# Last convolution of a four-layer block on groups of twelve units, with one buffer of turned samples, one output buffer and a gather ring of five

## The chip, the cores and the metric

The kernel runs on one core of a Trainium2 chip. The metric is the device time in microseconds of one execution; a kernel's time is the median of its runs.

## The reference, cut to what matters

The input x is 4 images of 32 channels and 96 x 96 pixels. Four residual layers follow one another, each on a group-normalised x (one group per channel): windowed attention with a halo, an LSTM along the image's width, a deformable 3 x 3 convolution, and a small orthogonal block transform. The change is in the third one:

```python
offset = conv2d(x, p_w, p_b, 1, 1)
m = sigmoid(conv2d(x, m_w, m_b, 1, 1))
...
x_off = g_lt * gather(qx_lt, qy_lt) + g_rb * gather(qx_rb, qy_rb) \
      + g_lb * gather(qx_lt, qy_rb) + g_rt * gather(qx_rb, qy_lt)
x_off = x_off * m
...
return conv2d(x_off, conv_w, None, stride=KS, padding=0)
```

For each pixel and each of nine taps, four neighbours of a position that the data decide are gathered, weighted and added up; the last convolution takes the nine samples of 32 channels of each pixel to 32 outputs.

## The kernel before, in words

The partitions of x are 4 bands of rows (J) times 32 channels. A band has 24 rows (R). Five instruction streams are written by hand, one for each engine, with semaphores between them; nothing is reordered.

The order of the large stages is the same in all streams: attention of images 0 and 1, LSTM of both, `prepare(0)`, attention(2), `prepare(1)`, attention(3), LSTM of 2 and 3, `prepare(2)`, some free points, `transform(0)`, `transform(1)`, `prepare(3)`, free points, `transform(2)`, free points, `transform(3)`. `prepare` builds the table of an image in DRAM and the indices and weights of its samples (offset convolution L1613 on TensorE, `pixel_math` on VectorE, chunks of 24 units).

The gathered work runs beside the other stages. A unit is 32 columns of one row in all four bands; an image has 72 units (24 rows of three), all images 288. For a unit:

- GpSimd issues nine gathers (L575, one for each tap) into the buffer `got` of its slot in a ring of RING = 6. Before, it waits for `reduced`, which says that the unit RING before has been read.
- VectorE multiplies by the weights (L875), adds the two halves into `red` (L877, signals `reduced`), adds again into `samp` (L880), and transposes 32 x 32 blocks into `turned` (L884, signals `samp_turned`).

Three units (GUNITS, 96 columns) make a group. TensorE's `convolve` takes a group: nine products (L1312), one for each tap, float32, each in two passes, so 18 rows in the trace; the last one signals `convolved`. `turned` has two buffers, and the first unit of group k waits on VectorE for group k - 2 to be convolved. Two groups (ADDS) share one of two outputs in bank 0 of PSUM, and when both are there VectorE's `add_rows` adds them to x (L890), signals `rows_added` and records statistics (L866) for the last layer's norm. TensorE waits for `rows_added` of all pairs before, ahead of the first group of a pair.

Where all this stands in the streams is set by points: places in every stage's loops at which VectorE (`point()`, L894) works off units until DUE says enough, and then additions that are due (ADD_AT), and TensorE (L1315) the convolutions that are due (CONVOLVE_AT). `due_units` (L122) gives the units due at each of 695 points: 47 by the end of attention(2), 55 after `prepare(1)`, 101 after attention(3), 130 after the LSTM, 138 after `prepare(2)`, and from there about one at a point. `convolution_points` (L141) puts a convolution two points after its last unit's point.

Other lines named further on: L956 is the row maximum of the attention's scores, L1391 and L1405 their products, L1422 the product with v, L1353 the values, L658 the exponentials, L1518 to L1520 the LSTM's input products, L1531 its recurrence, L1639 and L1648 the products of `transform`, L1261 its addition.

Of the kernel before, what the change touches and what calls it, by code (L numbers as in the profile page):

```python
# [9 lines left out]
ALU = mybir.AluOpType  # L10
# [51 lines left out]
GUNITS = NCOL  # L62
NGRP = UNITS // GUNITS
GN = GUNITS * BLK
ADDS = 2
NADD = NGRP // ADDS
SLOTS2 = 4
RING = 6
# [72 lines left out]
def convolution_points(due):  # L141

    convolve_at, add_at = [], []
    for k in range(B * NGRP):
        at = first_point(due, GUNITS * (k + 1)) + 2
        if k % ADDS == 0 and k:
            at = max(at, add_at[-1] + 1)
        convolve_at.append(at)
        if k % ADDS == ADDS - 1:
            add_at.append(at + 2)  # L150
    return convolve_at, add_at
# [13 lines left out]
def network(nc, x_in, l0, l1, l2, l3, out):  # L165
# [12 lines left out]
    with ctx:  # L178
# [30 lines left out]
        stats = sb("stats", [P, 2, 4, 6 * NADD])  # L209
# [5 lines left out]
        turned = sb("turned", [P, 2, NTAP, GN])  # L215
# [64 lines left out]
        out_ps = [bank[0][:, ADDS * GN * i:ADDS * GN * (i + 1)] for i in range(2)]  # L280
        mean_ps = bank[0][:, 2 * ADDS * GN:2 * ADDS * GN + 1]
        var_ps = bank[0][:, 2 * ADDS * GN + 1:2 * ADDS * GN + 2]
# [553 lines left out]
        def _(dve):  # L836
# [32 lines left out]
            def unit(uu):  # L869
# [12 lines left out]
                if i == 0:  # L882
                    wait(dve, convolved, k - 1)
                dve.transpose(turned[:, k % 2, :, BLK * i:BLK * (i + 1)], samp[:, :, :]).then_inc(samp_turned, 1)  # L884

            def add_rows(n):
                p, k = n // NADD, n % NADD
                dve.wait_ge(convolved, ADDS * (n + 1))
                rows = image(p)[:, ADDS * k:ADDS * (k + 1), :].rearrange("p h w -> p (h w)")
                dve.tensor_tensor(rows, out_ps[n % 2], rows, ALU.add).then_inc(rows_added, 1)  # L890
                dve.wait_ge(rows_added, n + 1)
                record(p, 3, k, rows)

            def point():  # L894
# [7 lines left out]
                while adds_done < B * NADD and ADD_AT[adds_done] <= i:  # L902
                    add_rows(adds_done)
                    adds_done += 1
# [348 lines left out]
            def transform(p):  # L1253
# [10 lines left out]
                combine(p, 3, NADD)  # L1264
# [26 lines left out]
        def _(pe):  # L1291
# [13 lines left out]
            def convolve(k):  # L1305
                n = k // ADDS
                pe.wait_ge(samp_turned, GUNITS * (k + 1))
                if k % ADDS == 0:
                    wait(pe, rows_added, n)
                at = GN * (k % ADDS)  # L1310
                for tap in range(NTAP):
                    mm = pe.matmul(out_ps[n % 2][:, at:at + GN], wout[:, tap, :], turned[:, k % 2, tap, :], start=(tap == 0), stop=(tap == NTAP - 1))  # L1312
# [449 lines left out]
```

## Time and profile before

| | us |
|---|---|
| median of 3 runs | 5197.14 |
| lowest and highest | 5180.39 and 5198.05 |
| profiled execution | 5187.82 |
| its span | 5185.7 |

| engine | busy, us | share of the span | instructions |
|---|---|---|---|
| TensorE, products | 2282.9 | 44% | 17800 |
| TensorE, weight loads | 1737.0 | 33% | 17800 |
| VectorE | 2085.4 | 40% | 3941 |
| ScalarE | 955.1 | 18% | 2070 |
| GpSimd | 2590.6 | 50% | 2614 |

In the rows below PE is TensorE, PEld its weight loads, DVE VectorE, ACT ScalarE, POOL GpSimd and SP the queue of SyncE. A row's time is from its dispatch; of a product the end is modelled. The idle time before an instruction is put down to a releaser: an instruction whose signal it waited for; "issue" is time in which the engine waited for nothing that the profile shows; "remote" (in the chain: another core or an unknown queue) is a signal for which the profile has no sender.

### The profile page before, as it was taken

The page shows a single profiled execution, that of the slowest core. Times are in us where ns is not written, and L with a number is a line of the kernel's source. Part 1 is how long each engine was busy: PE and PEld are TensorE (multiplying, and loading weights), DVE is VectorE, ACT ScalarE, POOL GpSimd, SP SyncE. Part 2 cuts the span into 40 slices and gives each one's busy share as a digit, 9 for nine tenths or more (in the row PEclk, how much of TensorE's full clock was granted, in tenths as well). Part 3 has the DMA queues.
Part 4 walks back from the last instruction along what each step waited for, and adds up shares of the span by engine and source line. Part 5 has one row for each costly group of instructions (what it writes and reads, how often), then busy time and mean ns, then how long its engine had stood idle before and what let it go on. Part 6 is the DMA issues. An engine that isn't in the chain of part 4 may idle for free.

```text
span 5185.7 us, 48495 instructions
## 1 busy us (share of the span) xinstructions
PE 2282.9 (44%) x17800; PEld 1737.0 (33%) x17800; DVE 2085.4 (40%) x3941; ACT 955.1 (18%) x2070; POOL 2590.6 (50%) x2614
## 2 busy tenths in 40 slices
PE   5878788555544445544356666223112100200102
PEld 4656688343333334333234444122011100100101
DVE  4757555444434353444344444414323212321322
ACT  3545444222111112211122222001000000000000
POOL 1000000455556646555634445657776776677574
PEclk9969899756556655656577787556555555555555
DMA  5535200243322233333121112113111111111111
GB/s 183 158 116 159 68 7 1 82 141 95 92 83 57 90 102 93 91 86 91 46 78 42 32 32 90 43 56 98 51 48 40 51 51 42 49 51 50 37 53 40
DMA packets 192240, 373.08 MB, mean 72 GB/s; under 512 B 58990, under 2 KB 88942, under 8 KB 191998
## 3 DMA queue, kind: packets, MB, share of 16 engines
q1 hardware_dynamic: 106676, 197.94, 12.4%
q0 software_dynamic: 82944, 170.04, 12.3%
q8 instruction: 142, 2.33, 0.2%
q10 hardware_dynamic: 2384, 2.00, 0.1%
q14 instruction: 94, 0.77, 0.0%
HBM read 264.55 MB, written 104.33 MB: 71 GB/s over the span
## 4 chain that ended last, share of the span: by engine, by line
another core or an unknown queue 27%; PE 22%; DVE 14%; issue 14%; POOL 13%; ACT 3%; DMA 1%; SPq 0%; DVEq 0%; POOLq 0%; ACTq 0%
POOL got L575 13%; DVE got L875 3%; PE gates L1531 2%; PE gates L1502 2%; PE bank L1312 2%; PE bank L1422 2%; PE bank L1613 2%; DVE mx L956 2%; PE gates L1391 1%; DVE red L877 1%; PE bank L1361 1%; PE gates L1405 1%; DVE samp L880 1%; PE bank L1368 1%
## 5 line engine op out<-in xcount | busy, mean ns | idle before, releaser
L575 POOL DMA_INDIRECT got<-sample_table,index x2592 | 2577.1, 994 | 2519.3 <-DVE index L1241 917.8
L1312 PE MATMUL bank<-turned,wout 128*128 128x96 f32 x1728 | 361.3, 385 | 1461.5 <-DVE x L890 682.3
L1312 PEld LDWEIGHTS bank<-turned,wout 128*128 128x128 f32 x1728 | 338.0, 294 | 1491.1 <-issue 767.1
L875 DVE TENSOR_TENSOR got<-got,weight 128x1152 f32<-128x1152 f32 x288 | 387.4, 1345 | 395.2 <-DMA got<-sample_table,index 394.8
L956 DVE TENSOR_REDUCE mx<-gates 128x2 f32<-128x392 f32 x576 | 298.7, 556 | 574.7 <-remote 312.9
L884 DVE STREAM_TRANSPOSE turned<-samp 128x288 f32<-128x288 f32 x288 | 137.8, 478 | 756.8 <-remote 721.3
L1422 PE MATMUL bank<-pt,v 98*18 98x128 f32 x4608 | 265.4, 333 | 204.2 <-issue 182.8
L658 ACT ACTIVATE pt<-gates 98x512 f32<-98x512 f32 x384 | 219.2, 594 | 507.3 <-remote 228.9
L598 ACT ACTIVATE std<-bank,eps 128x1 f32<-128x1 f32 x16 | 4.2, 261 | 1361.2 <-PE bank L1302 1345.2
L1391 PE MATMUL gates<-kst,qst 96*128 96x196 bf16 x1152 | 204.3, 300 | 106.7 <-DVE mx L956 56.5
L1531 PE MATMUL gates<-hist,whh 128*128 128x192 f32 x760 | 192.5, 410 | 123.9 <-DVE hist L1148 106.5
L1422 PEld LDWEIGHTS bank<-pt,v 98*18 98x18 f32 x4608 | 128.6, 111 | 288.1 <-issue 259.8
L877 DVE TENSOR_TENSOR red<-got 128x576 f32<-128x576 f32 x288 | 218.4, 758 | 12.8 <-DVE got L875 2.7
L1502 PE MATMUL gates<-hist,whh 128*128 128x96 f32 x1520 | 206.7, 282 | 37.2 <-DVE hist L1157 37.1
L1531 PEld LDWEIGHTS gates<-hist,whh 128*128 128x128 f32 x760 | 165.7, 244 | 147.8 <-DVE hist L1148 123.3
L1405 PE MATMUL gates<-qst,kst 98*98 98x128 bf16 x1536 | 180.2, 258 | 65.8 <-issue 57.5
L1502 PEld LDWEIGHTS gates<-hist,whh 128*128 128x128 f32 x1520 | 185.8, 193 | 53.3 <-DVE hist L1157 48.0
L1405 PEld LDWEIGHTS gates<-qst,kst 98*98 98x98 bf16 x1536 | 149.2, 157 | 77.8 <-issue 65.3
L1391 PEld LDWEIGHTS gates<-kst,qst 96*128 96x128 bf16 x1152 | 101.1, 113 | 210.6 <-issue 115.2
L658 ACT ACTIVATE pt<-bank 98x512 f32<-98x512 f32 x192 | 114.1, 594 | 284.0 <-remote 208.1
L1361 PE MATMUL bank<-osb,hrows 128*32 128x192 f32 x1536 | 127.7, 423 | 83.5 <-issue 71.8
L1613 PE MATMUL bank<-near,cw 128*128 128x384 f32 x432 | 155.2, 515 | 16.4 <-issue 14.6
(150 smaller groups left out, 3585.9 us busy)
## 6 DMA issues: line engine op xcount, KB each, us to landing
kst<-k_parts SPq DMA_DIRECT2D x96, 441.0 KB
got<-sample_table,index POOLq DMA_INDIRECT x2592
qst<-q_parts SPq DMA_DIRECT2D x96, 288.0 KB
k_parts<-kp SPq DMA_DIRECT2D x24, 882.0 KB
k_parts<-kp SPq DMA_DIRECT2D x24, 588.0 KB
q_parts<-qp SPq DMA_DIRECT2D x24, 576.0 KB
sample_table<-tab SPq DMA_DIRECT2D x8, 1568.0 KB
q_parts<-qp SPq DMA_DIRECT2D x24, 384.0 KB
```

What stands on the lines that cost most here:

```text
L575: pool.indirect_dma_start(out=got[:, uu % RING, n, :], out_offset=None, in_=tables[p], in_offset=bass.IndirectOffsetOnAxis(ap=at, axis=0)) ...
L658: act.activation(pt[:, n % PSLOTS].rearrange("p a c n -> p (a c n)"), st_ps[n % SLOTS][0:HKEYS, :], ACT.Exp).then_inc(exp_done, 1)
L875: dve.tensor_tensor(corners, corners, w, ALU.mult).then_inc(weighted, 1)
L877: dve.tensor_tensor(red[:, :, :], got[:, slot, :, 0:2 * C], got[:, slot, :, 2 * C:4 * C], ALU.add).then_inc(reduced, 1)
L956: dve.tensor_reduce(mx[:, U % 2, j // 3, 2 * (j % 3):2 * (j % 3) + 2], s_ps[j % 2][:, 0:2 * KEYS].rearrange("p (k n) -> p k n", n=KEYS), A ...
L1312: mm = pe.matmul(out_ps[n % 2][:, at:at + GN], wout[:, tap, :], turned[:, k % 2, tap, :], start=(tap == 0), stop=(tap == NTAP - 1))
L1391: mm = pe.matmul(s_ps[j % 2][:, KEYS * k:KEYS * (k + 1)], qst[0:ROWS, U % KR, j // 3, blk].rearrange("p s q -> p (s q)"), kst[0:ROWS, U % ...
L1405: mm = pe.matmul(st_ps[n % SLOTS][0:HKEYS, at:at + P], kst[0:ROWS + 2, U % KR, pair, blk, HKEYS * chunk:HKEYS * (chunk + 1)], qst[0:ROWS + ...
L1422: mm = pe.matmul(pv_ps[at:at + 2 * (D + 1), 2 * QS * s:2 * QS * (s + 1)], v[:, G % 2, 2 * (2 * s + k) + chunk, j, 2 * pair:2 * pair + 2, : ...
L1502: mm = pe.matmul(gate(a, n)[:, h:h + W], whh[:, w], hist[:, a, (t - 1) % HIST, :], start=False, stop=True, skip_group_check=True)
L1531: mm = pe.matmul(gates_all[:, at:at + 2 * W], whh[:, HID * g:HID * (g + 1)], hist[:, :, (t - 1) % HIST, :], start=False, stop=True, skip_g ...
L1613: mm = pe.matmul(off_ps[half][:, 0:CH // 2 * BLK], cw[:, tap, :], near[:, top:top + MROWS // 2, tap % 3:tap % 3 + W], start=(tap == 0), st ...
```

## The change

A group becomes twelve units, four rows of three: 384 columns. An image has 6 groups instead of 24. `turned` becomes one buffer of four rows by nine taps by 96 columns, and `convolve` multiplies each tap's weights with all four rows in one instruction. There is one output of 384 columns, added and recorded once per group. The first unit of a group waits for the convolution of the group just before it; the convolution waits for the addition of the group just before it. A convolution stands one point after its last unit's point (before: two), and the addition at the later of one point further and the point of the fifth unit after the group. The ring of gather buffers has five slots instead of six.

```diff
-GUNITS = NCOL
+GROWS = 4
+GUNITS = GROWS * NCOL
 NGRP = UNITS // GUNITS
 GN = GUNITS * BLK
-ADDS = 2
-NADD = NGRP // ADDS
+ADD_LAG = 5
 SLOTS2 = 4
-RING = 6
+RING = 5
...
     for k in range(B * NGRP):
-        at = first_point(due, GUNITS * (k + 1)) + 2
-        if k % ADDS == 0 and k:
-            at = max(at, add_at[-1] + 1)
+        at = first_point(due, GUNITS * (k + 1)) + 1
+        if k >= 1:
+            at = max(at, add_at[k - 1] + 1)
         convolve_at.append(at)
-        if k % ADDS == ADDS - 1:
-            add_at.append(at + 2)
+        add_at.append(max(at + 1, first_point(due, min(GUNITS * (k + 1) + ADD_LAG, B * UNITS))))
...
-        turned = sb("turned", [P, 2, NTAP, GN])
+        turned = sb("turned", [P, GROWS, NTAP, W])
...
-        out_ps = [bank[0][:, ADDS * GN * i:ADDS * GN * (i + 1)] for i in range(2)]
...
+        out_ps = bank[0][:, 0:GN]
...
                 if i == 0:
-                    wait(dve, convolved, k - 1)
-                dve.transpose(turned[:, k % 2, :, BLK * i:BLK * (i + 1)], samp[:, :, :]).then_inc(samp_turned, 1)
-
-            def add_rows(n):
-                p, k = n // NADD, n % NADD
-                dve.wait_ge(convolved, ADDS * (n + 1))
-                rows = image(p)[:, ADDS * k:ADDS * (k + 1), :].rearrange("p h w -> p (h w)")
-                dve.tensor_tensor(rows, out_ps[n % 2], rows, ALU.add).then_inc(rows_added, 1)
-                dve.wait_ge(rows_added, n + 1)
-                record(p, 3, k, rows)
+                    wait(dve, convolved, k)
+                dve.transpose(turned[:, i // NCOL, :, BLK * (i % NCOL):BLK * (i % NCOL + 1)], samp[:, :, :]).then_inc(samp_turned, 1)
+
+            def add_rows(k):
+                p, r = k // NGRP, k % NGRP
+                dve.wait_ge(convolved, k + 1)
+                rows = image(p)[:, GROWS * r:GROWS * (r + 1), :].rearrange("p h w -> p (h w)")
+                dve.tensor_tensor(rows, out_ps, rows, ALU.add).then_inc(rows_added, 1)
+                dve.wait_ge(rows_added, k + 1)
+                record(p, 3, r, rows)
...
             def convolve(k):
-                n = k // ADDS
                 pe.wait_ge(samp_turned, GUNITS * (k + 1))
-                if k % ADDS == 0:
-                    wait(pe, rows_added, n)
-                at = GN * (k % ADDS)
+                wait(pe, rows_added, k)
                 for tap in range(NTAP):
-                    mm = pe.matmul(out_ps[n % 2][:, at:at + GN], wout[:, tap, :], turned[:, k % 2, tap, :], start=(tap == 0), stop=(tap == NTAP - 1))
+                    mm = pe.matmul(out_ps, wout[:, tap, :], turned[:, :, tap, :], start=(tap == 0), stop=(tap == NTAP - 1))
                 mm.then_inc(convolved, 1)
```

## Rows read from the trace of the kernel before

**Rows 1.** The page: busy times (1) and costliest groups (5) of the whole span.
```profile
PE 2282.9 (44%) x17800; PEld 1737.0 (33%) x17800; DVE 2085.4 (40%) x3941; ACT 955.1 (18%) x2070; POOL 2590.6 (50%) x2614
...
L956 DVE TENSOR_REDUCE mx<-gates 128x2 f32<-128x392 f32 x576 | 298.7, 556 | 574.7 <-remote 312.9
```

**Rows 2.** Busy us (count) of PE, PEld, DVE, ACT, POOL by stretch, granted clock, DMA share, GB/s.
```profile
956.00:1786.00 830.00, 407.85 (x3118) 283.51 (x3117) 352.24 (x606) 152.64 (x276) 487.37 (x484) 0.59 0.31 88
...
2551.00:3186.00 635.00, 382.25 (x1792) 273.06 (x1790) 262.94 (x529) 154.67 (x330) 289.12 (x302) 0.75 0.18 49
...
3569.00:5186.00 1617.00, 229.37 (x1011) 202.04 (x1009) 438.14 (x651) 18.66 (x31) 1109.41 (x1116) 0.53 0.18 49
```

**Rows 3.** The gathers' line L575 from 3569 to the end: durations, idle before them.
```profile
L575 POOL DMA_INDIRECT got<-sample_table,index x1116: 938/944/2132, 3568.9 to 5133.8; - x186
...
  DVE red L877: 131.5, 17
```

**Rows 4.** Timeline of GpSimd: start, duration, instruction, idle time before it and releaser.
```profile
4418.28 0.94 POOL L575 DMA_INDIRECT got<-sample_table,index  x1 [0.30 <-issue]
4446.31 0.94 POOL L575 DMA_INDIRECT got<-sample_table,index  x1 [27.09 <-DVE red L877]
...
4902.66 0.94 POOL L575 DMA_INDIRECT got<-sample_table,index  x1 [14.19 <-DVE red L877]
```

**Rows 5.** Timeline of VectorE in the tail: one unit, and first transposes of groups.
```profile
4232.08 0.48 DVE L884 STREAM_TRANSPOSE turned<-samp 128x288 f32<-128x288 f32 x1 [39.32 <-remote]
...
4233.12 1.34 DVE L875 TENSOR_TENSOR got<-got,weight 128x1152 f32<-128x1152 f32 x1
...
4235.78 0.48 DVE L884 STREAM_TRANSPOSE turned<-samp 128x288 f32<-128x288 f32 x1
...
4282.48 0.48 DVE L884 STREAM_TRANSPOSE turned<-samp 128x288 f32<-128x288 f32 x1 [40.66 <-remote]
...
4332.88 0.48 DVE L884 STREAM_TRANSPOSE turned<-samp 128x288 f32<-128x288 f32 x1 [41.25 <-remote]
...
4898.71 0.48 DVE L884 STREAM_TRANSPOSE turned<-samp 128x288 f32<-128x288 f32 x1 [38.52 <-remote]
```

**Rows 6.** Timeline of TensorE in the tail: an undisturbed burst, and one that breaks off.
```profile
4147.43 4.16 PE L1312 MATMUL bank<-turned,wout 128*128 128x96 f32 x18 [11.13 <-DVE turned L884]
...
4239.35 2.91 PE L1312 MATMUL bank<-turned,wout 128*128 128x96 f32 x16 [2.31 <-DVE turned L884]
4243.20 0.32 PE L1312 MATMUL bank<-turned,wout 128*128 128x96 f32 x1 [0.93 <-issue]
4245.30 0.32 PE L1312 MATMUL bank<-turned,wout 128*128 128x96 f32 x1 [1.78 <-issue]
```

**Rows 7.** Timeline of TensorE in `prepare(1)`: single rows of the offset convolution.
```profile
1827.64 0.80 PE L1613 MATMUL bank<-near,cw 128*128 128x384 f32 x1 [1.30 <-issue]
1830.44 0.80 PE L1613 MATMUL bank<-near,cw 128*128 128x384 f32 x1 [2.00 <-issue]
```

**Rows 8.** The chain of waits, 930 to 975: the same products undisturbed, before any gather.
```profile
935.42 34.83 PE bank L1613 x108
```

**Rows 9.** Timeline at the end of a stand in attention(2): GpSimd and ScalarE.
```profile
1590.78 0.94 POOL L575 DMA_INDIRECT got<-sample_table,index  x1 [0.30 <-issue]
...
1592.57 0.60 ACT L658 ACTIVATE pt<-bank 98x512 f32<-98x512 f32 x1 [22.36 <-remote]
```

**Rows 10.** Timeline of the end: the last gather and the last addition.
```profile
5133.76 0.94 POOL L575 DMA_INDIRECT got<-sample_table,index  x1 [0.30 <-issue]
...
...
5164.29 0.36 DVE L890 TENSOR_TENSOR x<-bank,x 128x192 f32<-128x192 f32 x1 [4.25 <-PE bank L1312]
```

**Rows 11.** Timeline of TensorE in the second LSTM: a convolution.
```profile
2936.66 2.14 PE L1312 MATMUL bank<-turned,wout 128*128 128x96 f32 x18
```

**Rows 12.** Waits, 956 to 2551: of TensorE's L1312 and of GpSimd, us and times.
```profile
  DVE turned L884: 16.8, 7
...
POOL got L575 <- DVE red L877: 392.9, 63, 27.0
```

More of the change, by code:

```diff
@@ L208, in network @@
         shift = sb("shift", [P, 2, 4])
-        stats = sb("stats", [P, 2, 4, 6 * NADD])
+        stats = sb("stats", [P, 2, 4, 6 * NGRP])
         index = sb("index", [P, SLOTS2, CH, NTAP], I32)
@@ L279, in network @@
         bank = [bank0[:, :]] + [gates[i][:, 512 * h:512 * (h + 1)] for i in range(2) for h in range(2)] + [b[:, :] for b in last]
-        out_ps = [bank[0][:, ADDS * GN * i:ADDS * GN * (i + 1)] for i in range(2)]
-        mean_ps = bank[0][:, 2 * ADDS * GN:2 * ADDS * GN + 1]
-        var_ps = bank[0][:, 2 * ADDS * GN + 1:2 * ADDS * GN + 2]
+        out_ps = bank[0][:, 0:GN]
+        mean_ps = bank[0][:, GN:GN + 1]
+        var_ps = bank[0][:, GN + 1:GN + 2]
         s_ps = bank[1:3]
@@ L901, in point @@
                     units_done += 1
-                while adds_done < B * NADD and ADD_AT[adds_done] <= i:
+                while adds_done < B * NGRP and ADD_AT[adds_done] <= i:
                     add_rows(adds_done)
@@ L1262, in add @@
                                           ALU.add).then_inc(row_added, 1)
-                combine(p, 3, NADD)
+                combine(p, 3, NGRP)
                 for r in range(NT):
```

## The prediction

> **What bounds the kernel now.** I read the page first: GpSimd is busy for half of the span, nearly all of it with the 288 x 9 = 2592 gathers, and TensorE, VectorE and ScalarE are each under half [rows 1]. So no engine bounds the whole, and the stages have to be taken one by one. The table by stretch does that [rows 2]: two attention stretches with gathers beside them (956 to 1786 stands for both; the other is 1859 to 2551), the second LSTM (2551 to 3186), a mixed stretch, and from 3569 to the end the tail, 1617 us in which GpSimd is busy for 1109 us and TensorE for 229.
>
> In the tail GpSimd sets the pace. Its gathers start 1.25 us apart (0.94 of work, 0.30 of issue) [rows 4], nine to a unit, so 11.25 us for each unit. The waits of the tail say how it falls short of that: 1116 gathers (124 units), and 131.5 us in 17 waits for VectorE's `red` (L877), that is, for a free buffer of the ring [rows 3]. 1565 us less 131.5 are 1433, or 11.6 us per unit.
>
> Why does VectorE free buffers late, when a unit costs it only some 3.1 us, from the start of L875 at 4233.12 to the end of L884 at 4236.26 [rows 5]? The timeline of VectorE answers: the transpose of a group's first unit (L884) sits idle for 39 to 41 us, released by "remote", which on one core means a signal that no row explains, and those transposes start at 4232.08, 4282.48 and 4332.88, that is exactly 50.40 us apart [rows 5]. The only foreign wait in front of that instruction is `convolved`, TensorE's signal. TensorE's own rows show a convolution (18 rows: 9 taps in two passes of float32) as a burst of 4.1 us [rows 6], which can't explain 50. But the second burst of a pair stops after 16 rows and then goes on with one row in 2.1 us, as when a queue in front of the engine is full and drains slowly. I read it so: in these stretches TensorE's rows are handed over quickly and are finished, or signalled as finished, much later, at 50.40 / 18 = 2.80 us for a weight load and its product. A second place shows the same pace directly: at 1827.64 and 1830.44 single rows of the offset convolution (L1613, 384 columns each) are 2.80 us apart, the first two of a run of four [rows 7], while undisturbed 108 of them take 34.83 us, 0.32 each [rows 8].
>
> When does a slow stretch end? Each time GpSimd has stopped. At 1591.7 GpSimd goes idle with the ring full, and at 1592.57 ScalarE is released from a wait of 22.36 us [rows 9]; at 4888.5 it stops (14.19 us before 4902.66, [rows 4]) and at 4898.71 VectorE is released [rows 5]. So the kernel has a loop: gathers run, TensorE's signals come late, VectorE stands, the ring fills, GpSimd stops, TensorE catches up. Its price in the tail is the 131.5 us. Why the signals are late no row says. The granted clock over the tail is 0.53 [rows 2], that is almost throughout the lower level of 1.2 GHz.
>
> **The change part by part.**
>
> *Fewer, longer products in the tail.* Per twelve units TensorE had 4 x 18 = 72 rows of 96 columns and gets 18 of 384. In a slow stretch that was 4 x 50.4 = 201.6 us of signalling for 12 x 11.6 = 139 us of gathers: TensorE falls behind until GpSimd has to stop. If the pace is one per instruction, a group now takes 18 x 2.80 = 50.4 us in 139, and the backlog can't build. The trace has no 384-column convolution over `turned`, but L1613 has the same shape, the same weights' size and the 2.80 of [rows 7], so I take per instruction. The other end is a pace by columns, below.
>
> *One buffer of turned samples.* VectorE's first unit of a group now waits for the whole convolution of the group just before (`convolved` k instead of k - 1). The convolution starts when the last unit of the group is turned, the next unit arrives 11.6 us later, so VectorE stands 50.4 - 11.6 = 39 us in a slow stretch. Queued behind it on VectorE are the next units' multiplications; who waits for those is GpSimd.
>
> *Ring of five.* `reduced` of that first unit is given before its transpose, so GpSimd may go on for five units, 5 x 11.6 = 58 us, before it needs the next. 58 is over 39: the stand of VectorE is hidden. After it four units are worked off at 3.1 us each. The cover is 19 us; a conv that is over 19 us later than this costs GpSimd the excess. With the old ring it would be 70 against 39.
>
> *One output buffer.* TensorE waits for the addition of the group before (`rows_added`), which stands on VectorE five units after that group's end, seven before the next convolution: 7 x 11.6 us of cover in the tail, so nothing. The addition itself waits for its convolution 5 x 11.6 = 58 us after the group's end, against 50.4: hidden too, by 8 us.
>
> *Not every stall goes.* In the tail TensorE also has the offset convolutions (36 rows a chunk, two chunks in the tail) and transform(2) (3 rows of 18 products), whose signals are late in the same way and whose readers sit on VectorE with no slack. The 27.09 us stall before 4446.31 ends in transform(2) [rows 4]; I keep 25 us for it and 10 for each of two chunks. So of 131.5 about 45 stay, and **85 us go** (ends: 0 and 131).
>
> *The end.* Now the last gather ends at 5134.7, VectorE is still behind, two convolutions follow, and from the last add at 5164.29 to the end are 21.4 us (span 5185.7) [rows 10]. After the change the last gather is followed by some 2 us of landing, a unit of 3.1, one cold convolution of 18 x 0.64 = 11.6 (twice the 0.32 of [rows 8]), and the same 21.4: 38 instead of 51, **13 us less** (ends: 0 and 18).
>
> *Attention and LSTM beside gathers, 138 units or 11.5 groups.* TensorE's work per twelve units falls from 4 x 4.16 = 16.6 us [rows 6] to 11.6 at the lower clock, and from 4 x 2.14 = 8.6 [rows 11] to 5.8 at the full one: 2.8 to 5.0 us a group, 32 to 57 in all if TensorE is on the path. Against it: the convolution stands one point instead of two behind its last unit, so TensorE, in order, waits for VectorE's unit more often. Today such waits are 16.8 us in 7 times over both attentions [rows 12]; one unit of 3.1 us for each of 11 groups gives 34. And it comes in one block: in the LSTM a step of some 6.6 us (635 us for 96 steps, [rows 2]) hides a block of 2.14, and of 5.8 to 11.6 us perhaps 3 to 8 stick out, twice. Fewer instructions are queued in the slow stretches (36 instead of 144 per twelve units), but these last as long as GpSimd runs: 392.9 us of waits for `red` in 63 times [rows 12] show how often the loop turns there. The ring of five only moves the point at which GpSimd stops. I book **20 us less** and keep -120 to +100 for the range.
>
> The smaller edits are counted at nothing: 24 additions of 384 columns for 48 of 192, half the statistics' records, on a VectorE that is idle for over half of each stretch [rows 2].
>
> Sum against the profiled run's 5187.8: 5187.8 - 85 - 13 - 20 = 5070; the median of the runs is 9 above it, so 5080.
>
> **A rule against it.** In the tail, full of slow stretches, the granted clock is 0.53, so never under its lower level for long [rows 2], and L1613's long rows keep the 2.80 us [rows 7]. The Trainium skill (TensorE: Matmul & The Clock Gate, "Wait — 56ns, not 53.3ns?") has start-to-start distances in proportion to the columns at either clock, and under "Seeing it yourself" it tells that the recorded clock was unreliable at times and the gate seen stuck at a quarter. Were the slow stretches that, long products would be slower in proportion: the first rival, worked out from rows there.
>
> **The rivals.**
> - *The pace goes by columns* (no change). The load keeps 1.4 us, the product goes from 1.4 to 5.6: 18 x 7.0 = 126 us for a group. VectorE then stands 114 us of each 139, the ring covers 58, and GpSimd stops once per group, 10 to 14 us as now, about ten times: 100 to 140 us, what it has today. Only part of the end is won: 5180 to 5200. Against it: [rows 7]. Chance 0.12.
> - *Lockstep in the attentions* (slower). With one buffer, VectorE's first unit of each group waits for a convolution that TensorE has just begun, in a slow stretch, with the attention's own maxima (L956) queued behind that transpose. Then the attention stands until GpSimd has filled the ring, as ScalarE does for 22.36 us before 1592.57 [rows 9]. If 8 of the groups there are hit by 25 us more than now, plus 3 in the LSTM by 10, it costs 230 against the 98 won in the tail: about 5320. It decides against the change when more than 4 groups are hit so. For it: the page has 312.9 us of such unexplained waits before the maxima already [rows 1], so slow stretches are frequent there. Against: TensorE's point for the convolution lies ahead of VectorE's for the next unit, and in a slow stretch VectorE is held up at the next maximum anyway. Chance 0.13.
> - *The slow stretches vanish in the tail*, as TensorE gets too little to do: 131 + 15 us, with 50 in the attentions: about 5000. Chance 0.15.
>
> **How the numbers follow.** The forecast (5030 to 5150) has 0.57, the vanishing stalls 0.15, no change 0.12, lockstep 0.13, anything else 0.03. The range from 4965 to 5205 leaves out the far ends of the last ones, about 0.2. 0.5% is 26 us, about what a measurement of this kernel can tell from no change: faster 0.73, within 0.12, slower 0.15.
>
> **What would show it.** Right: waits of GpSimd for `red` after 3569 fall from 131.5 to about 45, L884 stands about 39 us once per twelve units (some 10 times), the gap from last gather to end is 38. Wrong: L884 stands over 58 us (pace by columns), the stretch 956 to 2551 grows (lockstep), or the LSTM stretch, 635 us now [rows 2], grows by more than 20 us.

## The result, and the profile after

| | us |
|---|---|
| before, median of 14 runs beside it | 5192.05 (5169.11 to 5213.05) |
| after, median of 14 runs | 5153.72 (5122.87 to 5180.26) |
| ratio, 95% interval | 0.9929, 0.9908 to 0.9950 |
| span of the profiled execution, before and after | 5185.7 and 5164.7 |

The change makes the kernel faster by 0.7%, 37 us (0.0071 x 5188). Forecast were 117 us less (5197 to 5080). The sign came as forecast, the size did not.

The page of the kernel after (busy times; costliest groups), against [rows 1]. The lines of kernel.py have moved up by one, later ones by up to four: L574 is the gather, L874, L876, L879 and L883 are multiplication, `red`, `samp` and transpose, L889 the addition, L1308 the convolution, L955 the maximum.

```profile
PE 2130.8 (41%) x16504; PEld 1517.0 (29%) x16504; DVE 2084.3 (40%) x3893; ACT 955.9 (19%) x2070; POOL 2612.0 (51%) x2614
...
L574 POOL DMA_INDIRECT got<-sample_table,index x2592 | 2598.6, 1003 | 2480.6 <-DVE index L1240 921.9
L1308 PE MATMUL bank<-turned,wout 128*128 128x384 f32 x432 | 194.7, 612 | 1331.7 <-issue 956.5
...
L955 DVE TENSOR_REDUCE mx<-gates 128x2 f32<-128x392 f32 x576 | 298.5, 556 | 557.0 <-remote 361.3
```

There are 1296 products fewer (17800 to 16504), and 152 us of TensorE's time are gone. The maxima still stand for "remote", 361.3 us against 312.9 [rows 1].

The same stretches as in [rows 2], and the second LSTM by itself in both kernels (first fence after, second before), by the same columns:

```profile
2523.00:3067.00 544.00, 325.25 (x1491) 222.92 (x1492) 230.65 (x452) 132.16 (x282) 255.76 (x262) 0.74 0.18 48
...
959.00:1786.00 827.00, 388.13 (x2927) 245.75 (x2926) 351.89 (x602) 153.15 (x277) 483.01 (x482) 0.59 0.31 90
2556.00:3191.00 635.00, 394.46 (x1624) 268.94 (x1624) 278.13 (x549) 158.69 (x335) 303.46 (x310) 0.77 0.20 56
3550.00:5165.00 1615.00, 145.07 (x386) 85.05 (x386) 424.82 (x596) 15.85 (x27) 1124.65 (x1116) 0.53 0.17 47
```
```profile
2518.00:3073.00 555.00, 332.21 (x1618) 235.75 (x1618) 228.14 (x448) 129.76 (x277) 253.52 (x261) 0.74 0.17 47
```

The bounds are those at which the same unit's first gather starts: unit 101 at 2518 before and 2523 after, unit 130 at 3073 and 3067, unit 138 at 3211 and 3191, unit 164 at 3569 and 3550. So in these two traces the attentions gave nothing (the first gather starts 3.5 us later after, 956.1 and 959.5; unit 101 is 5 us later), the LSTM gave 11 us, and units 130 to 138, in and around `prepare(2)`, gave 14. One trace each can't settle the attentions: up to unit 101 experiments 3, 8 and 12 run the same code as the kernel after, and from the first gather to unit 101 the four traces take 1563, 1549, 1535 and 1563 us. In the LSTM three of them, those without a pause there, take 544, 543 and 546 us, so the 11 us there stand clear. The tail from unit 164 to the last gather's end takes 1566 us before and 1567 after. What lies behind the last gather fell from 51.0 to 47.8. That is the whole difference of the spans, 21 us: 19 ahead of the tail, 3 at the end, and 1 lost in it. The medians differ by more, as the profiled execution of the kernel after (5166.8) lies 13 us over its median and that of before (5187.8) 4 us under.

How GpSimd waits in the tail after (its waits from 3550), and its three long stops (timeline; idle time before the gather in brackets), against [rows 3] and [rows 4]:

```profile
POOL got L574 <- issue: 342.8, 1106, 0.9
POOL got L574 <- DVE red L876: 99.7, 10, 40.8
...
3703.09 0.95 POOL L574 DMA_INDIRECT got<-sample_table,index  x1 [27.71 <-DVE red L876]
...
4031.76 0.95 POOL L574 DMA_INDIRECT got<-sample_table,index  x1 [40.85 <-DVE red L876]
...
4437.64 0.94 POOL L574 DMA_INDIRECT got<-sample_table,index  x1 [29.02 <-DVE red L876]
```

Ten waits instead of 17, and none of note after 4437. The first two of the three belong to the offset convolutions of the last image's second and third chunk, the third to `transform(2)`. Yet the sum only fell from 131.5 to 99.7. Of the 131.5, 10.67 lie before the gather at 3568.94, ahead of the tail, so the prediction began with 11 us too much: 120.8 became 99.7, 21 us.

What moved is seen on VectorE. First its waits at the transposes in the tail, before and after (waits), then its wait for each of the two chunks' offsets, before and after (timelines):

```profile
DVE turned L884 <- remote: 721.3, 23, 41.3
...
DVE turned L883 <- remote: 100.1, 7, 15.3
```
```profile
3679.57 0.98 DVE L1226 STREAM_TRANSPOSE raw<-ot 128x768 f32<-128x768 f32 x1 [32.05 <-issue]
...
3998.79 0.98 DVE L1226 STREAM_TRANSPOSE raw<-ot 128x768 f32<-128x768 f32 x1 [8.69 <-ACT ot L771]
```
```profile
3690.15 0.98 DVE L1225 STREAM_TRANSPOSE raw<-ot 128x768 f32<-128x768 f32 x1 [60.11 <-ACT ot L770]
...
4018.85 0.98 DVE L1225 STREAM_TRANSPOSE raw<-ot 128x768 f32<-128x768 f32 x1 [81.58 <-ACT ot L770]
```

The stands behind convolutions nearly went, and GpSimd's stops for them with them: all but the 27.09 us of `transform(2)`, 93.7 us, became 2.1. But before, GpSimd had no stop at the two chunks at all. After, VectorE stands 60 and 82 us there, over the 58 us of the ring, and 68.5 us of stops are new.

Where did these 21 us go? Without its stops a unit costs GpSimd (1565.8 - 120.8) / 124 = 11.65 us before, and (1567.1 - 99.7) / 124 = 11.83 after: 22 us for 124 units. The groups of gathers from 4765 to 5118 show it at its strongest, before (first fence) and after (second):

```profile
L575 POOL DMA_INDIRECT got<-sample_table,index x247 | 244.7, 991 | 109.7 <-issue 74.1 <-DVE red L877 35.6
```
```profile
L574 POOL DMA_INDIRECT got<-sample_table,index x252 | 272.1, 1080 | 80.4 <-issue 79.5 <-DVE red L876 0.9
...
4960.55 1.10 POOL L574 DMA_INDIRECT got<-sample_table,index  x1 [0.31 <-issue]
4961.95 1.10 POOL L574 DMA_INDIRECT got<-sample_table,index  x1 [0.30 <-issue]
4963.35 1.09 POOL L574 DMA_INDIRECT got<-sample_table,index  x1 [0.30 <-issue]
...
4971.05 1.79 POOL L574 DMA_INDIRECT got<-sample_table,index  x1 [0.30 <-issue]
4973.15 1.80 POOL L574 DMA_INDIRECT got<-sample_table,index  x1 [0.31 <-issue]
4975.25 1.10 POOL L574 DMA_INDIRECT got<-sample_table,index  x1 [0.30 <-issue]
```

The stops there are gone (35.6 to 0.9 us), and in the same 353 us only five gathers more are done, as the mean duration of one rises from 991 to 1080 ns. Undisturbed they start 1.25 us apart; here many do 1.40 apart, and some 2.10. TensorE's rows in a slow stretch stand 2.10 and 2.80 apart ([rows 6], [rows 7]). All of these are multiples of 0.70 us, which would fit something that both engines share; no run here separates it out.

The loop itself came as foreseen, and weaker. A group's first transpose, and the convolution before it (timelines of VectorE and TensorE), against [rows 5] and [rows 6]:

```profile
4996.74 0.48 DVE L883 STREAM_TRANSPOSE turned<-samp 128x288 f32<-128x288 f32 x1 [13.37 <-remote]
...
4970.49 8.47 PE L1308 MATMUL bank<-turned,wout 128*128 128x384 f32 x18 [142.27 <-issue]
```

The convolution is dispatched at 4970.49 and VectorE released at 4996.74, 26.3 us later, where 50.4 were forecast; so VectorE stands 13 us and not 39.

The end, against [rows 10]:

```profile
5115.95 0.95 POOL L574 DMA_INDIRECT got<-sample_table,index  x1 [0.30 <-issue]
...
5121.61 8.01 PE L1308 MATMUL bank<-turned,wout 128*128 128x384 f32 x18 [142.65 <-DVE turned L883]
...
5141.57 0.56 DVE L889 TENSOR_TENSOR x<-bank,x 128x384 f32<-128x384 f32 x1 [20.01 <-remote]
```

From the last gather's end (5116.9) it is 4.7 us to the convolution, 20.0 for it, and 23.1 from the addition to the end. The middle one should have been 11.6.

### The profile page after: what moved, and what is told of

Its sections match the earlier page's. It is cut to its first block, busy times and chain, and to the rows that moved or that the text cites. A ratio compares the mean times of both kernels' runs of the same rounds, so it can differ in the third digit from the quotient of the medians.

```text
span 5164.7 us, 45760 instructions
## 1 busy us (share of the span) xinstructions
PE 2130.8 (41%) x16504; PEld 1517.0 (29%) x16504; DVE 2084.3 (40%) x3893; ACT 955.9 (19%) x2070; POOL 2612.0 (51%) x2614
## 3 DMA queue, kind: packets, MB, share of 16 engines
q0 software_dynamic: 82944, 170.04, 12.3%
## 4 chain that ended last, share of the span: by engine, by line
another core or an unknown queue 16%; issue 16%; POOL 13%; PE 8%; DVE 8%; ACT 2%; DVEq 1%; DMA 0%; SPq 0%; POOLq 0%; ACTq 0%
POOL got L574 13%; PE gates L1527 3%; DVE got L874 2%; DVEq L1259 1%; DVE mx L955 1%; DVE red L876 1%; ACT sig L730 1%; PE gates L1514 1%; PE gates L1515 1%; PE gates L1516 1%; PE bank L1308 1%; DVE samp L879 1%; DVE prod L1141 0%; DVE gc L1145 0%
## 5 line engine op out<-in xcount | busy, mean ns | idle before, releaser
L574 POOL DMA_INDIRECT got<-sample_table,index x2592 | 2598.6, 1003 | 2480.6 <-DVE index L1240 921.9
L1308 PE MATMUL bank<-turned,wout 128*128 128x384 f32 x432 | 194.7, 612 | 1331.7 <-issue 956.5
L874 DVE TENSOR_TENSOR got<-got,weight 128x1152 f32<-128x1152 f32 x288 | 390.3, 1355 | 845.5 <-DMA got<-sample_table,index 845.1
L955 DVE TENSOR_REDUCE mx<-gates 128x2 f32<-128x392 f32 x576 | 298.5, 556 | 557.0 <-remote 361.3
L1308 PEld LDWEIGHTS bank<-turned,wout 128*128 128x128 f32 x432 | 102.3, 243 | 1423.0 <-issue 1208.7
L876 DVE TENSOR_TENSOR red<-got 128x576 f32<-128x576 f32 x288 | 218.3, 758 | 10.2 <-issue 0.3
L883 DVE STREAM_TRANSPOSE turned<-samp 128x288 f32<-128x288 f32 x288 | 137.8, 478 | 162.1 <-remote 109.6
```

The costliest lines, as they stand in the source:

```text
L574: pool.indirect_dma_start(out=got[:, uu % RING, n, :], out_offset=None, in_=tables[p], in_offset=bass.IndirectOffsetOnAxis(ap=at, axis=0)) ...
L874: dve.tensor_tensor(corners, corners, w, ALU.mult).then_inc(weighted, 1)
L876: dve.tensor_tensor(red[:, :, :], got[:, slot, :, 0:2 * C], got[:, slot, :, 2 * C:4 * C], ALU.add).then_inc(reduced, 1)
L955: dve.tensor_reduce(mx[:, U % 2, j // 3, 2 * (j % 3):2 * (j % 3) + 2], s_ps[j % 2][:, 0:2 * KEYS].rearrange("p (k n) -> p k n", n=KEYS), A ...
L1308: mm = pe.matmul(out_ps, wout[:, tap, :], turned[:, :, tap, :], start=(tap == 0), stop=(tap == NTAP - 1))
```

## The experiments

Every ratio is to the kernel before on the same chip, and 0.001 is 5.2 us. The first four ran beside one another, so did the next four, and the three after them.

**1. The ring of five alone.**

```diff
-RING = 6
+RING = 5
```

> The kernel before with a ring of five alone. Theory (the loop): a stand of VectorE ends some us after GpSimd has stopped, so a shorter ring only moves the stop forward: total within 20 us of before, waits for a free slot after 3569 us near 130 us as before. Rival (the ring's depth carries GpSimd over the stands): each of the dozen or so stops in the tail lasts up to 11 us longer, 80 to 130 us slower than before.

5207.9 us, ratio 1.0042 (1.0018 to 1.0065): 22 us slower, at the edge of the 20 expected. In the tail GpSimd's stops for `red` are 90.8 us in 8 times from 3565 on. Two more stops, each at the first gather of a unit, stand under "issue":

```profile
4814.49 0.95 POOL L575 DMA_INDIRECT got<-sample_table,index  x1 [13.04 <-issue]
...
4862.13 0.95 POOL L575 DMA_INDIRECT got<-sample_table,index  x1 [13.52 <-issue]
```

With them it is some 117 us, against 120.8 before: about the same, as the theory said. What rose is the rest: (1582.0 - 117.3) / 124 = 11.81 us for a unit, against 11.65. That is as much as in the kernel after (11.83), with the old groups and nearly the old stops. Two of the stops, 16.4 and 35.1 us, stand at the two chunks, where the ring of six had none. So both the dearer unit and the stops at the chunks come with the ring of five alone, though the latter are shorter than after (27.7 and 40.9). No run has the new groups with a ring of six, so the ring's share in the kernel after isn't measured.

**2. The change with short products.** Each product of 384 columns as four of 96.

```diff
-                for tap in range(NTAP):
-                    mm = pe.matmul(out_ps, wout[:, tap, :], turned[:, :, tap, :], start=(tap == 0), stop=(tap == NTAP - 1))
+                for r in range(GROWS):
+                    for tap in range(NTAP):
+                        mm = pe.matmul(out_ps[:, W * r:W * (r + 1)], wout[:, tap, :], turned[:, r, tap, :], start=(tap == 0), stop=(tap == NTAP - 1))
```

> The changed kernel with each product of 384 columns issued as four of 96, one row of x after the other: same groups, same buffers, same ring, only four times the instructions. Theory (signals come late per instruction): a convolution in a slow stretch is some 120 to 140 instructions of 1.4 us, 170 to 200 us, far over the 58 us of the ring, so GpSimd stops once per group: 100 to 250 us slower than the changed kernel. Rival (late by columns or by work): within 25 us of the changed kernel, since TensorE's own busy time rises only 5 us a group.

5240.88 us, ratio 1.0110 (1.0076 to 1.0144): (1.0110 - 0.9929) x 5188 = 94 us above the change, at the same columns in all; 100 to 250 were expected. Timelines of VectorE, TensorE and GpSimd:

```profile
4654.80 0.48 DVE L883 STREAM_TRANSPOSE turned<-samp 128x288 f32<-128x288 f32 x1 [66.24 <-PE bank L1309]
...
4733.58 7.30 PE L1309 MATMUL bank<-turned,wout 128*128 128x96 f32 x42 [78.89 <-issue]
...
4760.67 0.32 PE L1309 MATMUL bank<-turned,wout 128*128 128x96 f32 x1 [2.48 <-issue]
4763.47 0.32 PE L1309 MATMUL bank<-turned,wout 128*128 128x96 f32 x1 [2.48 <-issue]
4766.27 0.32 PE L1309 MATMUL bank<-turned,wout 128*128 128x96 f32 x1 [2.48 <-issue]
...
4658.10 0.94 POOL L574 DMA_INDIRECT got<-sample_table,index  x1 [17.45 <-DVE red L876]
```

42 rows go out without a hitch, and then one each 2.80 us, with 96 columns, as L1613 has with 384 [rows 7]. So in the backlog the pace is one per instruction. VectorE stands 66 us, over the 58 of the ring, and GpSimd stops once per group: the mechanism that the rival "pace by columns" had, set off by the count. From dispatch to VectorE's release a group of 72 takes 77 us (4733.58 to 4810.31), not the 170 to 200 expected: the slow pace doesn't hold for all of its rows. The granted clock from 4742 to 4800 is 0.53, almost throughout the lower level. By the Trainium skill (TensorE: Matmul & The Clock Gate, "Wait — 56ns, not 53.3ns?") start-to-start distances go with the columns at either level. The rows here, 2.80 us at 96 and at 384 columns, do not, so neither level of the clock accounts for them.

**3. The offset convolutions ahead of the free points.** In the last image those of the second and third chunk are issued before the points that precede them, not after; `offsets(m, False)` is `offsets` without its own point.

```diff
-                    offsets(m)
-                    if p == B - 1 and m < NCH - 1:
-                        points(REST[1 + m])
+                    if p < B - 1:
+                        offsets(m)
+                    else:
+                        if m == 0:
+                            offsets(0)
+                        else:
+                            points(2)
+                        if m < NCH - 1:
+                            offsets(m + 1, False)
+                            points(REST[1 + m])
```

> The changed kernel with the offset convolutions of chunks 1 and 2 of the last image issued on TensorE right behind the chunk before, ahead of the free points, so that their signals have many units' time to come. Theory (in the changed kernel the stalls moved to readers that follow late signals at once: 27.7 and 40.8 us at the two chunks): those two go, 50 to 65 us faster than the changed kernel, about 5095. Rival (GpSimd's stops are set elsewhere and would only move on to the next convolution): no more than 15 us.

5122.2 us, ratio 0.9880 (0.9850 to 0.9911), 25 us under the change, where 50 to 65 were expected. Waits from 3528, and the whole tail in one row:

```profile
POOL got L574 <- issue: 343.8, 1101, 1.4
POOL got L574 <- DVE red L876: 32.8, 15, 28.5
...
3528.00:5116.00 1588.00, 132.09 (x355) 78.76 (x353) 426.73 (x598) 15.25 (x26) 1163.68 (x1116) 0.53 0.16 48
```

The stops before the two chunks (27.7 and 40.9 us) are gone: 99.7 us became 32.8. But 1116 gathers are now busy for 1163.7 us against 1124.7: 39 of the 67 us were given back. A unit without its stops costs (1540.1 - 32.8) / 124 = 12.16 us here. Over the traces of the tail this price goes against the stops: 11.69 us with 166 us of stops (experiment 2), 11.83 with 100 (the change), 12.00 with 58 (experiment 7), 12.16 with 33 and 34 (this one and experiment 10). Experiment 1, with 11.81 and 117, and before, with 11.65 and 121, show that the stops alone don't fix it.

**4. Groups of six units, two buffers.**

```diff
-GROWS = 4
+GROWS = 2
-        turned = sb("turned", [P, GROWS, NTAP, W])
+        turned = sb("turned", [P, 2 * GROWS, NTAP, W])
```

> Groups of six units (192 columns), two buffers of turned samples (the same memory as the changed kernel's one), one output buffer, ring of five. TensorE's instructions for the convolution are half of before and twice those of the changed kernel. Theory (fewer instructions is what counts, the single buffer costs next to nothing): 36 instructions per 70 us of gathers leave no backlog in the tail, total within 20 us of the changed kernel. Rival (the single buffer holds up VectorE in the attentions and costs what the fewer instructions gain): 30 us or more faster than the changed kernel, visible between 956 and 3186 us.

5179.64 us, ratio 0.9990 (0.9970 to 1.0010). No transpose in the tail stands for `convolved`, the stops of GpSimd are 98.5 us in 11 times, as with twelve (99.7), and still it is 32 us slower than the change. Both expectations missed, that it would be within 20 us and that it would be 30 faster. The trace doesn't find the 32 us: units 101 to 164 take 1029 us against 1027, the tail 1572 against 1567, the end 47.0 against 47.8, and the 15 us more before unit 101 lie within the scatter of that stretch. That it has twice the instructions is the likeliest reason, but not a shown one.

At its end 18 products of 192 columns are signalled as late as the 18 of 384 of the change:

```profile
5152.36 0.36 DVE L889 TENSOR_TENSOR x<-bank,x 128x192 f32<-128x192 f32 x1 [20.19 <-remote]
```

**5 and 6. No gathers, and plain transfers in their place.** The first kernel gathers nothing and takes constants as samples; the second moves the same bytes from fixed rows of the same table, issued by GpSimd too.

The first:

```diff
-                    for n in range(NTAP):
...
+                    pool.sem_inc(gathered[uu % RING], 16 * NTAP)
```

> The changed kernel without its gathers: GpSimd only raises the semaphore of each unit, the samples are a constant, all other work is unchanged. Theory (TensorE's signals are late only while GpSimd issues gathers): no wait on a sender that the profile lacks is over 5 us, the attentions 2 and 3 take some 350 to 450 us each instead of 800, and the total is 3200 to 3700 us. Rival (late signals are a matter of TensorE alone or of the recording): such waits stay in the attentions, and the total stays over 4000 us.

The second:

```diff
-                        pool.indirect_dma_start(
-                            out=got[:, uu % RING, n, :], out_offset=None, in_=tables[p],
-                            in_offset=bass.IndirectOffsetOnAxis(ap=at, axis=0)).then_inc(gathered[uu % RING], 16)
+                        first = P * ((NTAP * u + n) % 76)
+                        pool.dma_start(got[:, uu % RING, n, :], tables[p][first:first + P, :]).then_inc(gathered[uu % RING], 16)
```

> The changed kernel with each gather replaced by a plain transfer of the same 128 rows of 512 bytes, issued by GpSimd in the same place (the samples are not the right ones). Theory 1 (the transfers' traffic or their issue by GpSimd makes the signals late): the late signals stay, with waits on an unknown sender of 17 us and more after convolutions in the tail. Theory 2 (it is the indirect form, GpSimd reading indices): they vanish and the total falls below 4800 us.

3095.47 us and 3194.98 us (one run each). Neither has a wait for "remote" at the maxima. The page of the second:

```profile
L574 POOL DMA_DIRECT2D got<-sample_table x2592 | 1370.2, 538 | 1748.1 <-DVE index L1238 913.1
...
L953 DVE TENSOR_REDUCE mx<-gates 128x2 f32<-128x392 f32 x576 | 295.9, 554 | 161.4 <-PE gates L1385 158.4
```

The traffic is as many bytes in as many packets (82944 on the gathers' queue), and denser. Therefore the late signals come with the indirect transfer, not with the bytes moved nor with TensorE's work. Whether it is GpSimd's reading of indices or the scattered rows, where the plain transfer reads 128 that stand side by side, isn't separated. The late signals and the price of a gather (1003 against 538 ns) are together what some 1960 of 5154 us hang on.

**7. One tap of nine.** The last convolution leaves out eight of its nine taps: 2 rows for 18.

```diff
-                for tap in range(NTAP):
-                    mm = pe.matmul(out_ps, wout[:, tap, :], turned[:, :, tap, :], start=(tap == 0), stop=(tap == NTAP - 1))
+                for tap in range(1):
+                    mm = pe.matmul(out_ps, wout[:, tap, :], turned[:, :, tap, :], start=True, stop=True)
```

> The changed kernel with one of nine taps in the last convolution, 2 rows for 18 (the other eight are left out). It bounds what any further cut of TensorE's instructions there can bring. Theory (what is left of the stalls belongs to other late signals: offset convolutions, transform(2), the attentions themselves): 20 to 60 us faster than the changed kernel, the stalls of 28, 41 and 29 us shrink by half or less. Rival (the convolution's instructions are still the cause): all three go and the attentions shorten by 50 us or more, 130 us or more faster.

5112.7 us, ratio 0.9839 (0.9793 to 0.9885): with nearly the whole convolution gone it is 47 us under the change. So what the whole convolution still costs in the kernel after is about 1%. The stop of 29.0 us at `transform(2)` stays, and the other two together fall from 68.5 to 27.1 us. At the end VectorE is released after 1.74 us and not 20.01.

**8. Without the multiplication.** From unit 164 on VectorE's L874 takes one of 36 slices only; the weights of the rest are left out.

```diff
-                dve.tensor_tensor(corners, corners, w, ALU.mult).then_inc(weighted, 1)
+                if uu < 164:
+                    dve.tensor_tensor(corners, corners, w, ALU.mult).then_inc(weighted, 1)
+                else:
+                    dve.tensor_tensor(corners[:, 0:1, :], corners[:, 0:1, :], w[:, 0:1, :], ALU.mult).then_inc(weighted, 1)
```

> The changed kernel with the multiplication by the weights cut to a thirty-sixth from unit 164 on (L874, 1.35 us of VectorE per unit left out). It tests whether VectorE's work beside the gathers is what makes a unit of GpSimd cost 11.85 us in the tail, where nine undisturbed gathers take 11.25. If so: gathers over 0.97 us become rare in the tail and a unit costs 11.3 to 11.5, 40 to 60 us faster than the changed kernel. If not: within 15 us of it, units of 12.4 to 12.6 us stay.

5129.43 us (one run). It is 24 us under the change's median, but in its trace unit 164 starts at 3518 and not 3550, ahead of anything that was changed. In the tail a unit costs 11.84 us, as before this edit (11.83), and the gathers that start 1.40 and 2.10 us apart stay. So VectorE's large read of the gathered tile isn't their cause. What is stays open.

**9. A pause on GpSimd.** Experiment 3, with 14 fills of a small tile ahead of the gathers of each unit below 130.

```diff
+                    if uu < 130:
+                        for _ in range(14):
+                            pool.memset(idle[:, :], 0.0).then_inc(pool_step, 1)
+                            steps += 1
+                            pool.wait_ge(pool_step, steps)
```

> a_early with a pause of GpSimd of some 3 to 5 us (14 small fills of a tile, each waited for) ahead of the gathers of every unit up to 129, that is, beside both attentions and the second LSTM. Theory (late signals need gathers that run on for long without a stop, and end some us after one): the stands of the attentions shrink, and the two stretches up to unit 101 are together over 60 us shorter than in a_early. Rival (they only need gathers; or a pause only delays units that VectorE then waits for): those stretches stay or grow by up to 130 x 4 us of which most is hidden, 0 to 150 us slower.

5065.76 us, ratio 0.9764 (0.9728 to 0.9800): the fastest kernel here, 60 us under experiment 3 by the ratios. Timeline of GpSimd:

```profile
1509.67 0.95 POOL L581 DMA_INDIRECT got<-sample_table,index  x1 [0.31 <-issue]
1510.62 3.63 POOL L576 MEMSET idle_fill<- 128x128 f32 x14
1514.53 1.05 POOL L581 DMA_INDIRECT got<-sample_table,index  x1 [0.27 <-DVE red L883]
```

The waits of 955 to 2510, first of the kernel after, then of this one:

```profile
ACT pt L657 <- remote: 404.6, 64, 33.0
POOL got L574 <- DVE red L876: 360.1, 63, 23.2
DVE mx L955 <- remote: 340.5, 43, 32.5
```
```profile
ACT pt L664 <- remote: 142.6, 46, 10.9
POOL got L581 <- DVE red L883: 16.2, 60, 0.3
DVE mx L962 <- remote: 12.9, 7, 5.9
DVE got L881 <- DMA got<-sample_table,index: 555.6, 68, 11.9
```

Before the maxima the late signals nearly vanish, before the exponentials a third is left, and GpSimd's stops go too. But the attentions gain no time by it (unit 101 at 2508 against 2501 in experiment 3, where over 60 us were expected), as VectorE now waits for the gathers: with the pause a unit costs GpSimd some 15.3 us (11.65 and 3.63), and 101 of them fill the 1553 us from the first gather to unit 101. GpSimd has become the bound there. The second LSTM, which has more time than gathers, gains: units 101 to 130 take 487 us instead of 543.

**10. A ring of four**, on experiment 3.

```diff
-RING = 5
+RING = 4
```

> a_early with a ring of four. Theory (a convolution in the tail now stands VectorE some 15 to 20 us, and a ring of four covers 3 to 4 units, 34 to 46 us): the tail stays within 15 us; in the attentions a shorter ring moves GpSimd's stops forward, neither gain nor loss: within 20 us of a_early. Rival (each slot carries GpSimd over stands, as the ring of five cost 22 us in the kernel before): 20 to 60 us slower.

5127.26 us, ratio 0.9882 (0.9850 to 0.9914), as with five (0.9880). VectorE stands 14 us there, and a ring of four covers 46.

**11. The convolution one point later** in attentions and LSTM, on experiment 3.

```diff
+        if k < B * NGRP - 1:
+            at = max(at, min(at + 1, first_point(due, GUNITS * (k + 1) + 1)))
```

> a_early with a convolution one point later wherever the next group's first unit is later too (in the attentions and the LSTM), that is, at the old distance of two points. It measures the cost that I booked for the shorter distance (TensorE waiting for VectorE's last unit, 34 us in all). If the booking holds: 15 to 40 us faster than a_early. If TensorE was not on the path there: within 10 us.

5128.0 us, ratio 0.9868 (0.9825 to 0.9911), against 0.9880: no difference. The shorter distance costs nothing that shows.

**12. The pause in the LSTM alone**, units 101 to 129.

```diff
-                    if uu < 130:
+                    if 101 <= uu < 130:
```

> The kernel with the early offset convolutions and the pause of 14 fills on GpSimd, but the pause only before the units 101 to 129, those beside the second LSTM, and no longer in the attentions. In the run with all pauses the stretch of units 101 to 130 took 487 us against 543 without any, and nothing was won up to unit 101. If a pause acts where it stands, because TensorE catches up in it, this kernel keeps those 50 to 56 us and takes 5055 to 5080. If the pauses in the attentions had part in it (by what they leave queued, or by the clock), the stretch stays above 510 us and the kernel takes 5085 to 5125. If the pauses in the attentions cost something that the LSTM's gain hid, it comes under 5050.

5086.53 us, ratio 0.9809 (0.9770 to 0.9849). The stretch of units 101 to 130 takes 492 us (2518 to 3010), so the gain in this stretch is made where the pause stands. The median is 7 us above the forecast range, with an interval that reaches into it. By the ratios it is 23 us over experiment 9, with intervals that overlap, so whether the pauses in the attentions have a part is open. In that stretch the stops of GpSimd fall from 223.3 us in 25 (experiment 3) to these, by the waits:

```profile
POOL idle_fill L576 <- DVE red L883: 44.3, 8, 13.1
```

## Why the prediction was right in sign and wrong in size

*What bounds the kernel.* The reading held: late signals of TensorE, VectorE standing, the ring full, GpSimd stopping. Experiments 5 and 6 show what the rows of before could not, that the indirect gathers bring them about. Experiment 2 shows the pace of 2.80 us per instruction at 96 columns, so the choice between instructions and columns was right, and the rival "pace by columns" is out. With it VectorE's stands in the tail fell as foreseen, and further.

*The tail, 85 us forecast, nothing measured.* This is the step that failed, in three terms.
- "10 for each of two offset chunks" was 27.7 and 40.9. The 10 had no row of a chunk in the tail behind them: I had read only stops of 14 and 27 us there [rows 4]. "25 for transform(2)" was 29.0. Experiment 3 takes the two away and shows that they were these. Nor were they left over from before: they are new, and the cover of the ring (58 us) had been held against the stand behind a convolution alone, not against the 60 and 82 us at the chunks. They came with the ring of five by itself, shorter (experiment 1).
- The sum began with 131.5 where 120.8 lie in the tail.
- A unit was held to cost 11.6 us whatever stops there are. It rose to 11.83, 22 us over the tail, against 21 us of stops saved. Experiment 3 repeats it: 39 of 67 us given back. But experiment 1 has the same rise (11.81) with hardly a stop taken away, so missing stops alone don't account for it; and experiment 2 has a ring of five and 11.69, so the ring alone doesn't either. That gathers slow down was in no row that I had read. Why they do is open.

*One buffer, ring of five.* "VectorE stands 39 us" was 13, as a convolution on its own takes 26.3 us to be signalled, and not 18 x 2.80. The 50.40 was read where convolutions stood behind one another. That the first rows of one on its own go fast would fit this and experiment 2 (77 us for 72 rows), but no row shows it. The conclusion, that the ring hides the stand, held for the convolutions, with more room than booked (experiment 10). Stands of 60 to 82 us aren't hidden, neither behind a convolution (experiment 2) nor at a chunk.

*The end, 13 forecast, 3 measured.* The convolution "18 x 0.64 = 11.6" took 20.0. Its rows do start 0.64 us apart at first, but the signal comes 12 us after the burst, though no gather has been issued for 4.7 us. In experiment 2 72 short rows at the same place are signalled at once (11.2 us), and in experiment 6 the 18 long ones too (9.2 us). 18 products of 192 columns are as late as those of 384 (20.2 us, experiment 4), so the length of the products doesn't decide it, and the number of instructions doesn't either. What does is open.

*Attention and LSTM, 20 forecast, 19 measured*, but not as worked out. The LSTM and units 130 to 138 gave 25, of which the ring of five alone gives 14 by its trace (679 us from unit 101 to 138, against 693 before and 668 after). The attentions gave nothing that one trace can tell, with a scatter of 28 us. The 34 us booked against it for the shorter distance weren't there (experiment 11). That the total agreed is luck.

*The rivals.* No lockstep: the waits of the maxima for "remote" rose from 312.0 to 340.5 us (955 to 2510), and the attentions took 1563 us against 1562. The slow stretches didn't vanish, in the tail or elsewhere; a pause on GpSimd takes most of them away in the attentions (experiment 9), which less work for TensorE does not (experiment 7).

## What to carry to other kernels

When an engine stands for a signal that no row explains, look whether it comes whenever another engine stops: then the two form a loop. Taking stops away may go with slower work between them, so book less than the stops' length. When a change holds two parts, here new groups and a shorter ring, run each alone before the sum is written. Beside dense indirect gathers use few, long TensorE instructions (the same columns in four times the instructions cost 94 us), and let the gathering engine rest a few microseconds per unit where it has slack; where it is itself the bound, that gains nothing. A stop found in one place tells how long it lasts there, and every other place with the same cause needs its own estimate. A place without a stop today, as the two chunks, can have one when the stops ahead of it go.

## What the runs showed of the hardware that was not expected

- Indirect gathers from GpSimd (128 rows of 512 bytes each) make TensorE's completion signals late; plain transfers of as many bytes, from rows side by side, do not (experiment 6: 3195 us against 5154). In the backlog it is 2.80 us per load and product, at 96 as at 384 columns.
- 14 fills, 3.63 us, between nine gathers and the next nine cut the waits of the maxima for "remote" from 340.5 to 12.9 us, and those of the exponentials from 404.6 to 142.6.
- An indirect gather costs GpSimd 0.94 us and 0.30 to the next; in long runs without a stop 1.10 and 1.79 appear. A plain transfer costs 0.54.
- 18 products of 384 columns after the last gather were signalled 20.0 us after dispatch, 18 of 192 after 20.2, 72 products of 96 columns at the same place after 11.2.
